# Linear attention without the last chunk's state at the end of a sequence

## The edit

In an odd segment the turn of k and the product into the increment run for three chunks rather than four, and ScalarE scales only the columns that were turned. `n_states(seg)`, which the folding already used, gives 4 for segments 0 and 2 and 3 for segments 1 and 3. VectorE's instructions stay as they were.

```diff
                     pe.wait_ge(q_sb, 2 * t + 1)
-                    for j in range(TPS):
+                    for j in range(n_states(seg)):
                         last = pe.transpose(bank[a][:, j * P:(j + 1) * P], k[:, a, j * P:(j + 1) * P], keep.ident[:])
...
                     pe.wait_ge(v_sb, 2 * t + 2)
-                    for j in range(TPS):
+                    for j in range(n_states(seg)):
                         last = pe.matmul(bank[6 + a][:, j * P:(j + 1) * P], kd[:, a, j * P:(j + 1) * P], v[:, j, a, :], start=True, stop=True)
...
                     act.wait_ge(t_mm, 2 * t + 1 + a)
-                    act.activation(kd[:, a, :], bank[a][:], ACT.Copy, scale=k_dec[:, a:a + 1]).then_inc(kd_sb, 1)
+                    used = slice(0, n_states(seg) * P)
+                    act.activation(kd[:, a, used], bank[a][:, used], ACT.Copy, scale=k_dec[:, a:a + 1]).then_inc(kd_sb, 1)
```

## The computation

```python
def step(kv, blk):
    qi, ki, vi = blk
    o_inter = jnp.einsum('bhmd,bhde->bhme', qi * q_decay, kv)
    qk = jnp.einsum('bhmd,bhnd->bhmn', qi, ki) * diag_decay
    o_intra = jnp.einsum('bhmn,bhne->bhme', qk, vi)
    kv_new = block_decay * kv + jnp.einsum('bhmd,bhme->bhde', ki * k_decay, vi)
    return (kv_new, o_inter + o_intra)
kv0 = jnp.zeros((b, h, d, d), dtype=jnp.float32)
_, out = jax.lax.scan(step, kv0, (qb, kb, vb))
```

## The kernel as it stood

| | us |
|---|---|
| median of 3 runs | 1204.62 |
| lowest and highest run | 1197.87, 1205.65 |
| span of the profiled execution | 1198.6 |
| PE busy in the span | 1134.0 (95%) |
| DVE busy | 756.3 (63%) |
| ACT busy | 513.5 (43%) |
| POOL busy | 240.8 (20%) |

### Profiler output for the unedited kernel

How to read it: one execution, slowest core, us unless ns; L and a number is a source line. 1 busy time by engine, 2 the same in 40 slices (tenths; PEclk the granted TensorE clock), 3 DMA queues, 4 the chain that set the end, 5 groups by cost and what they waited for, 6 DMA issues and landing times. The chain is left out here.

```text
span 1198.6 us, 19843 instructions
## 1 busy us (share of the span) xinstructions
PE 1134.0 (95%) x7044; PEld 993.3 (83%) x7044; DVE 756.3 (63%) x1600; ACT 513.5 (43%) x969; POOL 240.8 (20%) x274
## 2 busy tenths in 40 slices
PE   5999999999999999999999996889999779989997
PEld 4988988988989889889898995667776668878897
DVE  4765665666656647657567578754445975786656
ACT  5576344344443443444434555422222356554322
POOL 1012010110100101101001002033332742322211
PEclk9999999999999999999999997899999958999999
DMA  4001001000001001001000003733333324000001
GB/s 149 10 1 36 10 1 36 9 0 35 9 0 40 4 0 44 0 0 44 0 0 1 1 2 120 228 93 106 106 106 91 95 82 146 1 1 1 19 18 36
DMA packets 29212, 50.33 MB, mean 42 GB/s; under 512 B 5122, under 2 KB 19426, under 8 KB 27874
## 3 DMA queue, kind: packets, MB, share of 16 engines
q1 hardware_dynamic: 24978, 38.68, 9.8%
q0 software_dynamic: 3840, 10.49, 3.3%
q10 hardware_dynamic: 336, 0.39, 0.1%
HBM read 36.70 MB, written 10.49 MB: 39 GB/s over the span
## 5 line engine op out<-in xcount | busy, mean ns | idle before, releaser
L635 POOL TENSOR_TENSOR linear_out_row<-linear_out_row,lin_sq 128x512 f32<-128x512 f32 x64 | 91.3, 1426 | 598.7 <-ACT lin_sq L536 595.7
L42 PE MATMUL lin_bank<-keep_xT_hi,lin_w_hi 128*128 128x512 f32 x384 | 155.4, 405 | 2.6 <-DVE keep_xT_lo L244 2.6
L591 DVE TENSOR_TENSOR lin_st<-lin_bank,lin_mask 128x512 f32<-128x512 f32 x64 | 44.3, 692 | 174.9 <-PE lin_bank L446 174.9
L43 PE MATMUL lin_bank<-keep_xT_lo,lin_w_hi 128*128 128x512 f32 x384 | 152.6, 397 | 0.0
L44 PE MATMUL lin_bank<-keep_xT_hi,lin_w_lo 128*128 128x512 f32 x384 | 152.5, 397 | 0.0
L532 ACT ACTIVATE lin_o<-lin_bank 128x512 f32<-128x512 f32 x64 | 38.3, 598 | 189.9 <-PE lin_bank L477 189.9
L473 PE MATMUL lin_bank<-lin_st,lin_v 128*128 128x128 f32 x512 | 94.0, 275 | 0.0
L42 PEld LDWEIGHTS lin_bank<-keep_xT_hi,lin_w_hi 128*128 128x128 f32 x384 | 72.9, 190 | 17.9 <-issue 3.0
L44 PEld LDWEIGHTS lin_bank<-keep_xT_hi,lin_w_lo 128*128 128x128 f32 x384 | 72.5, 189 | 17.8
L477 PE MATMUL lin_bank<-lin_qd,lin_state 128*128 128x128 f32 x448 | 87.2, 276 | 0.0
L43 PEld LDWEIGHTS lin_bank<-keep_xT_lo,lin_w_hi 128*128 128x128 f32 x384 | 72.8, 189 | 14.8
(11 more groups left out here) (395 smaller groups left out, 2775.9 us busy)
## 6 DMA issues: line engine op xcount, KB each, us to landing
lin_raw<-in_wp SPq DMA_DIRECT2D x8, 1024.0 KB, 4.8
sorted_y<-shared_loaded SPq DMA_DIRECT2D x48, 128.0 KB, 2.1
experts_up_expert_up<-in_wgu SPq DMA_DIRECT2D x16, 352.0 KB, 7.2
keep_x<-in_x SPq DMA_DIRECT2D x4, 512.0 KB, 7.3
lin_raw_out<-in_wop SPq DMA_DIRECT2D x8, 256.0 KB, 2.6
tokens_x<-linear_out_row SPq DMA_DIRECT2D x4, 512.0 KB, 10.6
linear_out_row<-in_ffn_up SPq DMA_DIRECT2D x2, 1024.0 KB, 5.9
tail_q<-tail_qT SPq DMA_DIRECT2D x28, 64.0 KB, 2.0
```

What stands on the lines that cost most here:

```text
L42: nc.tensor.matmul(out, lh, rh, start=first, stop=False, skip_group_check=skip)
L43: nc.tensor.matmul(out, lh, rl, start=False, stop=False, skip_group_check=skip)
L591: dve.tensor_tensor(C4(st[:, a, :]), C4(bank[2 + a][:]), mask[:, a:a + 1, :].broadcast_to([P, TPS, P]), ALU.mult).then_inc(st_sb, 1)
L635: pool.tensor_tensor(part, part, sq[:, a, :], ALU.add).then_inc(squares_sb, 1)
```

## Measured

The edit saved 0.94% of the run time.

The changed kernel takes 1190.04 us (median of 8 runs, 1185.68 to 1191.99), the kernel before 1198.95 us (median of 8, 1197.11 to 1205.65, its first three among them), so the medians lie 8.9 us apart. The ratio of the two sets of runs is 0.9906, with a 95% interval of 0.9892 to 0.992: 0.94% faster, which on 1198.95 us is 11.3 us, with 9.6 to 12.9 inside the interval. The quotient of the medians is 0.9926 and that of the means 0.9908; they differ because three of the eight runs before lie at 1204 to 1206 us and five at 1197 to 1200. The stretch of the attention that is read further down is a finer measure.

The account below looks back on a forecast made before the run. The prediction took TensorE to bound the first attention: 11.6 us saved over sixteen odd segments, less under 1 us lost in segments 3, made about 11 us off 1204.62, so 1193 us, range 1185 to 1199.

Parts of the forecast that it names:

- TensorE sets the pace, and the scaling lies off the path: First attention: TensorE, busy 98.00 of 98.00 us, sets the time; ScalarE's shorter scaling brings nothing.
- 0.72 us for an odd segment, 11.6 us in all: First attention: each odd segment loses two turns (0.25 us) and four state matmul instructions (0.48 us); sixteen segments give 11.6 us.
- 0 to 0.1 us lost in each segment 3, because VectorE splits weights ahead of its folds: Segment 3: TensorE may wait for VectorE's first fold, giving back 0 to 0.1 us in eight segments, under 1 us.
- About 11 us: Whole kernel: the summed gain, 0.9% of 1204.62 us.
- What follows only moves forward: After the first attention: the later stages should only start earlier, with no gain or loss of their own counted.
- The rival: a lower clock behind the attention: Behind the attention (478 us) the mean clock falls from 0.93 to 0.90, costing about 14 us; slower by over 1%: 0.04.
- 1193 us: Whole kernel: the forecast time, with a range of 1185 to 1199 us; faster by over 1% had a chance of 0.42.

## Looking back

### Why the prediction was right in the main, and where it was off

The main cause of the measured 0.94% is that TensorE sets the pace of the first attention and had 96 instructions fewer to issue. Over a stretch longer than a whole pass it was busy 98.00 of 98.00 us before and 96.00 of 96.00 after, at a granted clock of 1.00. Cutting the turns alone shortened the attention by 3.60 us, cutting the state matmuls alone by 7.25, and both by 10.74, while putting ScalarE's full-width scaling back changed the last seven passes by 0.01 us.

- *TensorE sets the pace, and the scaling lies off the path.* Right, by the numbers just given. The forecast took 98.00 us for the length of a pass; a pass is 87.2 us, and the 98.00 us hold one and an eighth. No term of its sum goes by that length.
- *0.72 us for an odd segment, 11.6 us in all.* Right in kind, slightly too large in size. An odd segment shortened by 0.66 us; with 0.02 us from each segment 0 and 2, seven passes gave 9.52 us for fourteen odd segments, 0.68 us each, and sixteen of those make 10.9. Counted that way, an instruction that leaves gives back 0.117 us (turns) or 0.114 us (state matmuls), not 0.124 and 0.119. The forecast had divided the distance from one group's first load to the next group's first load by the count, and that distance also holds the step to the next kind of instruction, which stays. From the first load of eight turns to the next group are 0.99 us and from that of six 0.78: the difference of 0.21 us is what two turns are worth within the segment, 0.105 us each. For sixteen and twelve instructions of the state matmuls it is 1.90 and 1.45 us, 0.45 us or 0.113 each.
- *The same price by the Trainium skill.* The Trainium skill, "TensorE: Matmul & The Clock Gate", section "LDWEIGHTS (loading the stationary operand)", gives a load as its columns divided by 1.2, in ns, so 107 ns for 128 columns. An estimate from that page is 6 x 107 ns = 0.64 us for the six loads (two turns, two state matmuls of two instructions each) that an odd segment loses; the measured 0.66 us is near it, but no run here shows that the load is what sets the price. The section "Back-to-back issue gap" has about 81 ns for pairs of load and matmul with 128 columns in sustained flow; here the measurement is 105 to 117 ns, and it decides.
- *0 to 0.1 us lost in each segment 3, because VectorE splits weights ahead of its folds.* The loss came out at the lower end, nothing. Segment 3 shortened by 0.66 us, as much as segment 1 (21.79 to 21.13 both). But the mechanism is real: the first fold starts at 273.96 and takes about 0.36 us (2.13 for six), the load of its reader starts at 274.36, so some 0.04 us are left of about 0.5. With one more chunk left out, segment 3 gave 0.23 us where segment 1 gave 0.67, and the load of the reader stood 0.38 us for the fold. In the last pass, where VectorE has no next weights to split, there was no such wait and segment 3 gave 0.69 us; so the loss can come in seven segments, not in the eight of the forecast.
- *About 11 us.* It is partly luck that this fits the 10.74 us of the attention so well: the price made the 11.6 us some 0.9 us too large, and the allowance for a loss that did not come took most of that off again.
- *What follows only moves forward.* Nothing speaks against it, within a scatter of 4.5 us. From the attention's last group of squares to the end, six traces of kernels with the same code there took 472.8 to 477.3 us. The profiled pair differs by 3.56 us in the favour of the change; that lies inside the scatter, so no effect of the change is shown there.
- *The rival: a lower clock behind the attention.* It did not come; the mean was 0.93 there before and after.
- *1193 us.* Measured 1190.04. The forecast started from 1204.62, the median of three runs; eight runs of the same kernel have 1198.95, 5.7 us less, and 11 us from there would have been 1188. The gain between the medians of eight was 8.9 us, by the ratio of the runs 11.3 and in the attention's traces 10.74. The total came within 3 us because the start was too high and the gain between the medians smaller than forecast; the 10.74 us fit better than the total.

### What to carry to other kernels

Where one engine is busy without a break, as TensorE was here, work that leaves it can pay in full at its marginal price, which is what one instruction more or less changes: take that price from two groups of the same kind with different counts, or from the length of one group, and not from the distance to the next kind of work. Before counting on more of the same, look for the engine whose result is read next: here 0.5 us of slack in one segment of two held for the first chunk left out and not for the second. Read a change of 1% in a stretch with a start and an end of its own, since stages with the same code differed by up to 4.5 us between traces.

### What the runs showed of the hardware

In segment 3 of the first pass TensorE, busy without a break before, waits about 2.1 us for ScalarE, in all six traces. In two of them the granted clock then fell to about 0.5 (1.2 GHz) for between 3 and 4 us, in the other four it stayed at 1.00 (2.4 GHz). The end of the wait in the kernel with the whole change, where the clock stayed, and in the one with the scaling left wide, where it fell:

```profile
94.76 0.55 PE L439 MATMUL lin_bank<-keep_ident,lin_k 128*128 128x128 f32 x3 [2.15 <-ACT lin_k L509]
...
95.28 1.88 PE L439 MATMUL lin_bank<-keep_ident,lin_k 128*128 128x128 f32 x6 [2.15 <-ACT lin_k L509]
```

The dip cost 1.05 us with the scaling left wide (25.21 against 24.16 us for the segment) and 1.45 or more with two chunks left out. What decides whether the same wait is followed by a dip was not tested. The Trainium skill, "TensorE: Matmul & The Clock Gate", section "What's actually happening", states of the start of a kernel that the number of slow matmuls varies from run to run of the same kernel; each kernel was traced once here, so no run shows whether one and the same kernel takes both levels.
